# First units of two products split in their sum, the start reordered, and a last block with its bias added by TensorE

### What is the reference?

```python
def selective_scan(u, delta, A, Bp, Cp):
    dA  = exp(einsum('blr,dr->bld', delta, A))
    dBu = einsum('blr,dr->bld', delta, Bp) * u
    # per step: xs = dA*xs + dBu ; ds = ds + u*xs   (xs starts at 0, ds at 1)
    return einsum('bld,dr->blr', xs_seq, Cp), ds_seq

def attn(x):
    u, z = split(x @ W_in.T)
    u = silu(conv3(u) + conv_b)              # depthwise, width 3
    delta = softplus(u @ W_dt.T)
    x_c, d_acc = selective_scan(u, delta, -exp(A_proj), B_proj, C_proj)
    return (x_c * z * d_acc) @ W_out.T

def ffn(x):                                   # one of 8 experts
    idx = argmax(log_softmax(logits) + gumbel(u))
    return x @ W[idx] + b[idx]

x = x + layernorm(attn(layernorm(x)))         # x: 16 x 2048 x 1024, f32
x = x + layernorm(ffn(layernorm(x)))
```

### What does the change do?

- DT, from the second phase on: units 0 and 1 each multiply k = 0 to 11 first and then k = 12 to 15. From block 3 on these two units use banks 0 and 1, so they no longer wait for the taps (the convolution on VectorE) to free a bank. The transposes and FFN products of the block before move one or two units back.
- C: unit 0 stops after k = 11, Z units 0 and 1 come between, then k = 12 to 15.
- Start: the halo rows' copy goes ahead of the norm of the third tile, U's first halves go between the transposes of the third and fourth tiles, block 1's statistics, norms and transposes sit one to two units later, and some weight loads are issued after the norms.
- Last block: the bias is split into three bf16 parts in rows 0, 32 and 64 (high part, remainder, remainder of that), and TensorE adds them to the FFN sum by a matmul with a selecting matrix. Statistics and the residual sum then read PSUM directly, the constant is added by ScalarE, which also copies the turned tiles, and the last tile is multiplied and measured by halves.

```diff
 def dt_bank(it, m):
+    if it > 2:
+
+        return m if m < 2 else (m - 2) % 4 + 2
     return ([2, 3, 4, 5] if it < 2 else [4, 5, 2, 3])[local(it, m) % 4]
 
 
...
+        b3 = xn[:, 0:DM]
+        sel = xn[:, DM:DM + 128]
+        b3r = x1[:, 0:DM]
...
                     if g >= 2:
                         e.wait_ge(v_th, c - 1)
+                elif g >= 2:
+                    e.wait_ge(a_th, g - 1)
...
                 elif 2 <= it < NIT - 1 and g == 0:
-                    e.wait_ge(v_h, 2 * (4 * it + 4))
-                elif it == NIT - 1 and g < 3:
-                    e.wait_ge(v_h, 2 * (4 * it + (2, 3, 4)[g]))
-                if it == NIT - 1 and g == 3:
-                    e.wait_ge(v_f, 2 * (4 * it + 1))
-                elif it < NIT - 1 and g >= 1:
+                    e.wait_ge(a_dt, 2 * unit(it + 1, 1) + 2)
+                if g >= 1:
                     e.wait_ge(v_f, 2 * c)
...
+            def ff_bias(g):
+
+                b = ff_bank(NIT - 1, g)
+                if g < 3:
+                    e.wait_ge(v_h, 2 * (4 * (NIT - 1) + (2, 3, 4)[g]))
+                else:
+                    e.wait_ge(v_fs, 2)
+                if g == 0:
+                    e.wait_ge(v_b3, 10)
+                for hf in range(2):
+                    e.matmul(bank(b + hf), sel[0:96, :], b3[0:96, hf * 512:(hf + 1) * 512],
+                             start=True, stop=False)
+
+            def ff_part(g, k, hf):
+                i = e.matmul(bank(ff_bank(NIT - 1, g) + hf),
+                             hnT[:, (g % 2) * DM + k * 128:(g % 2) * DM + (k + 1) * 128],
+                             wf_sb[:, k * DM + hf * 512:k * DM + hf * 512 + 512],
+                             start=False, stop=(k == 7))
+                return i
+
+            def ff_last(g, k0, k1):
+                if k0 == 0:
+                    ff_bias(g)
+                    e.wait_ge(a_th, g + 1)
+                for k in range(k0, k1):
+                    for hf in range(2):
+                        i = ff_part(g, k, hf)
+                if k1 == 8:
+                    i.then_inc(pe_ff, 1)
+
+            def ff_final():
+
+                ff_bias(3)
+                e.wait_ge(a_th, 4)
+                for k in range(8):
+                    i = ff_part(3, k, 0)
+                i.then_inc(pe_f3, 1)
+                for k in range(8):
+                    i = ff_part(3, k, 1)
+                i.then_inc(pe_f3, 1)
 
...
-            def dt_unit(it, m, n):
+            def dt_unit(it, m, n, k0=0, k1=16):
                 j = local(it, m)
-                if j >= 4:
+                if k0 == 0 and j >= (4 if it < 3 else 6):
                     e.wait_ge(a_dt, 2 * (unit(it, m) - 4) + 2)
-                elif it < 2:
+                elif k0 == 0 and it < 2:
                     e.wait_ge(v_conv, 62 if j < 2 else 64)
-                else:
+                elif k0 == 0 and it == 2:
                     e.wait_ge(v_conv, 32 * it + (28 if j < 2 else 32))
-                for k in range(16):
+                elif k0 == 0 and j < 2:
+                    e.wait_ge(v_h, 2 * 4 * it)
+                elif k0 == 0:
+                    e.wait_ge(v_conv, 32 * it + 32)
+                for k in range(k0, k1):
                     if m == 0:
                         e.wait_ge(a_u, 16 * it + k + 1)
                     i = e.matmul(bank(dt_bank(it, m)), wt(n, k), mt(ud[it], k),
                                  start=(k == 0), stop=(k == 15))
-                i.then_inc(pe_dt, 1)
+                if k1 == 16:
+                    i.then_inc(pe_dt, 1)
 
...
-            def c_unit(it, m, n):
+            def c_unit(it, m, n, k0=0, k1=16):
                 j, u = local(it, m), unit(it, m)
-                if j < 3:
+                if k0 == 0 and j < 3:
                     e.wait_ge(v_xs, 2 * (base(max(0, it - 1)) + (29 if it < 2 else 13) + j) + 2)
-                else:
+                elif k0 == 0:
                     e.wait_ge(v_y, u - 2)
-                for k in range(16):
+                for k in range(k0, k1):
                     if m == 0:
                         e.wait_ge(g_xh, unit(it, k) + 1)
                     i = e.matmul(bank(A_BANK[c_ring(it, m)]), wt(n, k), mt(xh[it], k),
                                  start=(k == 0), stop=(k == 15))
-                i.then_inc(pe_c, 1)
+                if k1 == 16:
+                    i.then_inc(pe_c, 1)
 
...
             for t in (0, 1, -1):
                 x_tile(0, t)
+            u_half(0, 0)
             x_tile(0, 2)
-            for m in range(3):
-                u_half(m, 0)
+            u_half(1, 0)
             x_tile(0, 3)
+            u_half(2, 0)
...
-                        if m in (6, 8, 10, 12):
-                            x_tile(1, (m - 6) // 2)
+                        if m in (8, 10, 12, 14):
+                            x_tile(1, m // 2 - 4)
...
-                        if m == 2:
+                        if m == 3:
...
-                    if ph > 1 and m in (1, 4, 7, 10):
+                    if ph > 1 and m in (2, 5, 8, 11):
                         h_tile(it - 1, m // 3)
-                    wait_weights(e, n0 + 8 + m)
-                    for b in its:
-                        dt_unit(b, m, n0 + 8 + m)
-                    if ph > 1 and m in (1, 4, 7, 10):
-                        ff_tile(it - 1, m // 3)
+                    if ph > 0 and m == 0:
+
+                        wait_weights(e, n0 + 8)
+                        dt_unit(it, 0, n0 + 8, 0, 12)
+                        wait_weights(e, n0 + 9)
+                        dt_unit(it, 1, n0 + 9, 0, 12)
+                        dt_unit(it, 0, n0 + 8, 12, 16)
+                        dt_unit(it, 1, n0 + 9, 12, 16)
+                    elif ph == 0 or m > 1:
+                        wait_weights(e, n0 + 8 + m)
+                        for b in its:
+                            dt_unit(b, m, n0 + 8 + m)
+                    if ph > 1 and m in (3, 6, 9, 12):
+                        ff_tile(it - 1, m // 3 - 1)
 
...
-                        c_unit(b, 2 * p, n)
+                        c_unit(b, 2 * p, n, 0, 12 if p == 0 and b == it else 16)
                     wait_weights(e, n + 1)
                     for m in (2 * p, 2 * p + 1):
                         for b in its:
                             z_unit(b, m, n + 1)
+                        if m == 0:
+
+                            c_unit(it, 0, n, 12, 16)
...
             h_tile(last, 1)
-            ff_tile(last, 0)
+            ff_last(0, 0, 8)
             h_tile(last, 2)
-            ff_tile(last, 1)
-            ff_tile(last, 2)
+            ff_last(1, 0, 8)
+            ff_last(2, 0, 4)
             h_tile(last, 3)
-            ff_tile(last, 3)
+            ff_last(2, 4, 8)
+            ff_final()
 
...
+            def ff_stats_last(g):
+                c = 4 * (NIT - 1) + g
+                b = ff_bank(NIT - 1, g)
+                e.wait_ge(pe_ff, c + 1)
+                stats(4, c, bank(b), bank(b + 1))
+
+            def ff_stats_final():
+                c = 4 * NIT - 1
+                b = ff_bank(NIT - 1, 3)
+                e.wait_ge(pe_f3, 1)
+                e.bn_stats(st(4, c, 0, 6), bank(b)).then_inc(v_s[4], 1)
+                e.wait_ge(pe_f3, 2)
+                e.bn_stats(st(4, c, 6, 12), bank(b + 1)).then_inc(v_s[4], 1)
+                e.wait_ge(v_s[4], 3 * c + 2)
+                e.bn_aggr(st(4, c, 12, 14), st(4, c, 0, 12)).then_inc(v_s[4], 1)
+
+            def ff_sum(g):
+
+                c = 4 * (NIT - 1) + g
+                b = ff_bank(NIT - 1, g)
+                e.wait_ge(g_l[4], 4 * c + 2)
+                for hf in range(2):
+                    a = slot(h, g, DM)[:, hf * 512:(hf + 1) * 512]
+                    e.scalar_tensor_tensor(a, bank(b + hf), st(4, c, 15, 16), a,
+                                           op0=ALU.mult, op1=ALU.add).then_inc(v_fs, 1)
+
+            def bias_parts():
+                e.wait_ge(a_x1, xn_done(NIT - 1, 3))
+                e.wait_ge(pe_x, x_ord(NIT - 1, 3) + 1)
+                e.memset(sel[0:96, :], 0.0).then_inc(v_b3, 1)
+                e.tensor_copy(b3[0:96, :], bias[0:96, :]).then_inc(v_b3, 1)
+                e.wait_ge(v_b3, 1)
+                e.memset(sel[0:1, :], 1.0).then_inc(v_b3, 1)
+                e.memset(sel[32:33, :], 1.0).then_inc(v_b3, 1)
+                e.memset(sel[64:65, :], 1.0).then_inc(v_b3, 1)
+                e.wait_ge(v_b3, 2)
+                e.tensor_tensor(b3r[0:96, :], bias[0:96, :], b3[0:96, :],
+                                op=ALU.subtract).then_inc(v_b3, 1)
+                e.wait_ge(v_b3, 6)
+                e.tensor_copy(b3[32:64, :], b3r[32:64, :]).then_inc(v_b3, 1)
+                e.tensor_copy(b3[64:96, :], b3r[64:96, :]).then_inc(v_b3, 1)
+                e.wait_ge(v_b3, 8)
+                e.tensor_tensor(b3r[64:96, :], b3r[64:96, :], b3[64:96, :],
+                                op=ALU.subtract).then_inc(v_b3, 1)
+                e.wait_ge(v_b3, 9)
```

(98 more changed lines are left out.)

### What did one profiled run look like?

The page is one execution under the profiler, slowest core; times in us unless marked ns, Lnnn a source line. Parts: engine busy times, 40 slices in busy tenths (PEclk is TensorE's granted clock), DMA queues, the critical chain, the costliest instruction groups (busy, mean ns, idle before and its releaser), DMA issues.

```text
span 2664.6 us, 37577 instructions; the slowest of 8 cores (2657.9 to 2664.6 us)
## 1 busy us (share of the span) xinstructions
PE 2599.1 (98%) x13320; PEld 1281.1 (48%) x13320; DVE 1256.2 (47%) x1903; ACT 596.1 (22%) x843; POOL 347.1 (13%) x756
## 2 busy tenths in 40 slices
PE   6999999999999999999999999999999999999997
PEld 5644444445444455444554445444464444644443
DVE  5304654227356444364444635346353463534625
ACT  5542210004321024200242003410134101341001
POOL 2101112112111001110011101011010110101102
PEclk9999999999999999999999999999999999999999
DMA  7987659943445543556336563355623556235440
GB/s 191 202 217 194 187 148 196 198 127 88 143 120 181 178 135 97 168 166 187 114 96 181 166 198 103 111 170 163 198 88 113 174 164 194 84 123 173 150 140 32
DMA packets 110457, 403.57 MB, mean 151 GB/s; under 512 B 12740, under 2 KB 12740, under 8 KB 108228
## 3 DMA queue, kind: packets, MB, share of 16 engines
q1 hardware_dynamic: 97460, 360.79, 43.4%
q0 software_dynamic: 12816, 40.38, 9.9%
HBM read 382.25 MB, written 58.72 MB: 165 GB/s over the span
## 4 chain that ended last, share of the span: by engine, by line
PE 90%; DMA 3%; DVE 3%; issue 1%; ACT 1%; POOL 0%; SPq 0%; DVEq 0%; ACTq 0%; POOLq 0%
PE ps L528 16%; PE ps L515 16%; PE ps L502 16%; PE ps L541 15%; PE ps L400 8%; PE ps L553 8%; PE ps L474 6%; PE ps L452 4%; DMA wr<-s_w 2%; DMA wf_sb<-x 1%; DVE xs L695 1%; ACT xs L1059 1%; DVE xs L698 1%; PE ps L429 0%; PE ps L360 0%
## 5 line engine op out<-in xcount | busy, mean ns | idle before, releaser
L502 PE MATMUL ps<-act,wr 128*128 128x512 bf16 x2048 | 452.7, 379 | 11.6 <-ACT act L1064 8.4
L541 PE MATMUL ps<-act,wr 128*128 128x512 bf16 x1792 | 402.3, 379 | 5.5 <-POOL act L1237 4.0
L528 PE MATMUL ps<-act,wr 128*128 128x512 bf16 x1536 | 348.9, 381 | 2.4 <-DMA wr<-s_w 2.4
L515 PE MATMUL ps<-act,wr 128*128 128x512 bf16 x1536 | 347.2, 379 | 0.0
L502 PEld LDWEIGHTS ps<-act,wr 128*128 128x128 bf16 x2048 | 199.1, 98 | 250.4 <-issue 17.3
L804 DVE TENSOR_TENSOR db<-ps,act 128x512 f32<-128x512 f32 x128 | 88.5, 692 | 460.6 <-PE ps L528 460.6
L541 PEld LDWEIGHTS ps<-act,wr 128*128 128x128 bf16 x1792 | 173.8, 98 | 214.9 <-issue 8.8
L528 PEld LDWEIGHTS ps<-act,wr 128*128 128x128 bf16 x1536 | 150.5, 98 | 185.3 <-issue 5.0
L515 PEld LDWEIGHTS ps<-act,wr 128*128 128x128 bf16 x1536 | 150.0, 98 | 181.0
L474 PE MATMUL ps<-xnT,wr 128*128 128x258 bf16 x2000 | 230.9, 274 | 5.3 <-DVE xs L698 4.2
L553 PE MATMUL ps<-xnT,wr 128*128 128x512 bf16 x1024 | 232.8, 380 | 0.0
(11 more groups left out here) (103 smaller groups left out, 2198.9 us busy)
## 6 DMA issues: line engine op xcount, KB each, us to landing
wr<-s_w SPq DMA_DIRECT2D x480, 512.0 KB, 3.8
s_w<-wr SPq DMA_DIRECT2D x80, 512.0 KB, 7.8
wr<-wst POOLq DMA_DIRECT2D x64, 512.0 KB, 9.1
h<-x SPq DMA_DIRECT2D x32, 512.0 KB, 5.9
o<-h SPq DMA_DIRECT2D x31, 512.0 KB, 6.1
h<-wst SPq DMA_DIRECT2D x11, 1024.0 KB, 6.4
x<-x SPq DMA_DIRECT2D x22, 512.0 KB, 5.7
ffs<-wst SPq DMA_DIRECT2D x5, 1024.0 KB, 6.3
```

Of the source, the lines that this page charges most:

```text
L502: i = e.matmul(bank(dt_bank(it, m)), wt(n, k), mt(ud[it], k), start=(k == 0), stop=(k == 15))
L515: i = e.matmul(bank(A_BANK[j % 3]), wt(n, k), mt(dl[it], k), start=(k == 0), stop=(k == 15))
L528: i = e.matmul(bank(B_BANK[j % 3]), wt(n, k), mt(dl[it], k), start=(k == 0), stop=(k == 15))
L541: i = e.matmul(bank(A_BANK[c_ring(it, m)]), wt(n, k), mt(xh[it], k), start=(k == 0), stop=(k == 15))
```

### How fast was the old version?

| | us |
|---|---|
| time, median of 3 runs | 2668.92 (2668.03 to 2669.3) |
| the profiled execution's own time | 2666.11 |
| its span on the slowest core | 2664.6 |
| TensorE busy in it | 2599.1 (98%) |
| VectorE busy | 1256.2 (47%) |
| ScalarE busy | 596.1 (22%) |
| GpSimd busy | 347.1 (13%) |

### What did the forecast say?

The prediction took TensorE as the bound, busy 98% of the span, with its standstill to be won. Terms 10.3 + 3.8 + 4.5 + 7.3 = 25.9 us off gave 2643.0 us, range 2637 to 2651.

### Did it help?

Run time went down by 1.2%.

| | before | after |
|---|---|---|
| times, us | 2668.48 (2668.02 to 2669.3) | 2638.83 and 2637.39 |
| the profiled execution's own time | 2666.11 | 2638.83 |
| its span on the slowest core | 2664.6 | 2637.2 |
| TensorE busy in it | 2599.1 | 2595.2 |

The ratio of the times is 0.9883, 95% interval 0.9866 to 0.99: 31.2 us less (26.7 to 35.8) by the times, 27.4 us less by the two profiled spans.

What follows compares the result with a forecast made beforehand.

Steps and rivals of the forecast that it cites:

- the four places: Where TensorE stands still: first unit of DT, first unit of C, start and end; 25.9 us off in sum.
- DT's first units: First unit of DT: waits for SiLU (8.4 us) and last taps (3.2 us) mostly go; 10.3 us off.
- C's first unit: First unit of C: two Z units, 3.6 us, stand before 4.0 us of waiting for the rounded scan; 3.8 us off.
- The start: Kernel start: U some 2.7 us earlier, second halves without a stop, part lost in ScalarE's queue; 4.5 us off.
- The end: Last block: bias in PSUM, statistics by halves, TensorE done near 2647.3, last sum near 2652; 7.3 us off.
- The way to a slower kernel: Last phase, start, DT: some 8 us of bias parts, ScalarE's queue and reordered transposes; near 2675 us; slower 0.02.

### Why was the prediction right, and where its sizes were off?

The forecast was 25.9 us less, 2643.0 us. Measured were 2638.1 us, 31.2 us less by the ratio of the times (26.7 to 35.8) and 27.4 us between the profiled spans. The direction, the bound (TensorE, and what counts is the time it stands still) and the four places were right; the forecast was too small, and the measured time is near the lower edge of its range. The main cause of the measured gain is that the late quarter (k = 12 to 15) of the first sums of DT and C, whose operands come last, now has other matmuls in front of it. With both splits taken out of the changed kernel it took 2664.5 us against 2638.1. With DT's first units also on their old banks, where no other effect mixes in, it took 2657.6 us without splits and 2642.4 with them, 15.2 us. The stages say the same: 1.91 us in each of five blocks, 0.68 in block 2 and 0.83 at C in each of six, 15.2 us.

**DT's first units, forecast 10.3 us, measured 12.9.** The mechanism was right: all 8.4 us of waiting for SiLU and 2.1 of the 3.2 us for taps are gone. Of the 24 matmuls counted as standing before the late quarter only the 12 of unit 1 are new there, 2.6 us by 216 ns each; that was enough. The term was mis-sized because it counted only idle time. A matmul takes 379 ns from start to end, but in a stream the next one starts 216 ns after it (32 matmuls from 1665.76 to 1672.66 us); behind a stop this overlap is missing, so each stop costs 0.16 us beside its idle, the refill. Three stops in a block: 0.36 + 0.44 + 1.14 + 3 x 0.163 = 2.43 us, and U with DT became 2.44 us shorter (122.60 to 120.16). The Trainium skill, in TensorE: Matmul & The Clock Gate, section Single matmul latency, puts a matmul by itself at (398 + N) / 2.4 ns in the warm state, 379 ns for 512 columns; the trace agrees, with a mean of 379 ns over DT's 2048 matmuls.

**C's first unit, forecast 3.8 us, measured 5.0.** The same omission: 0.66 us idle and 0.16 of refill are 0.83 us, six times. The forecast also had two Z units, 3.6 us, in front of the late quarter. The kernel puts one there, 1.75 us. The slip did no harm, as the stop to be hidden was 0.66 us.

**The start, forecast 4.5 us, measured 3.5 in the median of the eight cores** (DT's start from 94.4 to 90.9 us; 2.5 us between the slowest cores of the two profiles), and up to 4.6 us in three other kernels with the same start. U's second halves do start 2.7 us sooner, and ScalarE's queue does take back a part, as forecast. Not foreseen was where: the copies of block 1's last turned tile and its halo had come to stand behind ScalarE's work on unit 14, so TensorE waited 2.2 us for them, and on six cores the clock fell behind that wait, which cost 1.6 us. With these copies one unit sooner the wait was 0.30 us and DT started at 88.8 us in the median, though two new waits for taps, 0.34 and 0.87 us, took back most of what the cores with a steady clock gained; the whole time didn't show the difference (ratio to the kernel before 0.989 against 0.9883). With the old start put back the slowest core's span was 3.4 us longer.

**The end, forecast 7.3 us, measured 6.6** on the slowest cores (6.5 in the median of eight). TensorE is done 45.13 us after the last block's first W_out matmul, 48.85 before, and the last arithmetic 49.7 us after it, 57.1 before: 7.4 us, close to the 7.3 of the forecast. Half of it, 3.7 us, lies in TensorE and half in the shorter work behind it (4.55 us instead of 8.26). Then 0.8 us were given back, since the last store landed 6.05 us behind the last arithmetic and 5.22 before, a term that was left out. Which part of the new end brings how much was not tried; the old end put back as a whole cost 8 us in the time, with intervals that hold 6.6.

**The way to a slower kernel**, in which the bias parts on VectorE hold up the last phase, ScalarE's queue swallows the gain at the start and the moved transposes block DT, did not come. The bias parts take 6 us of VectorE in the last phase, forecast as 8, and that block's U and DT are as long as the others'. The reordered transposes cost nothing: with them, but neither splits nor new banks, U and DT took the 122.60 us of before.

**What the sum hid.** It took the freed banks and the split for two gains that add. They don't. On the slowest core the banks alone, with no split, made a block 1.68 us longer (124.28 against 122.60): TensorE came to the late SiLU sooner, waited 0.96 + 1.14 us instead of 0.44 + 1.14 us, and behind these waits the granted clock fell (a mean of 0.73 over 4 us; 17 matmuls took 5.53 us instead of 3.85). In the nine of 40 cases over all cores in which the clock stayed, the block took what it took before: the banks alone gain nothing. With the split they save 0.53 us. The forecast came out near the measured time because both were in.

The four terms measured on traces (12.9, 5.0, 3.5 and 6.6) sum to 28.0 us, against 31.2 (26.7 to 35.8) of the times. With the 2.5 us of the two slowest cores for the start they sum to 27.0, against 27.4 between these two spans. The rest of the 31.2 lies within the interval and stays open.

### What carries over to other kernels?

Where a sum has to wait for its last operands, put other independent matmuls ahead of that tail rather than ahead of the whole sum, and count what a stop costs as its idle plus the refill (here 0.16 us), times the number of stops. Before freeing an early wait, look at what the engine runs into next: a stop that only moves can join the one behind it and bring the clock down, so that one half of a change can be a loss until its partner is in. Where several queues feed a start, look at which copy stands last in the feeding engine's queue, not only at that engine's total work.

### What did the runs show of the hardware?

Whether the granted clock falls behind a short wait differs between cores that run the same program. In block 2's U, one wait of about 2.0 us was followed by 16 matmuls in about 5.3 us on four cores and in about 3.6 us on the four others, in the kernel before and again in the changed one, where it was another set of four. A wait of 2.2 us at the changed start was followed by the fall on six cores of eight (granted 0.57 to 0.60 in the 4 us from 60 us on four of them), and on four, one and two cores of eight in three other kernels with the same start; a wait of 1.10 us at the same place in the kernel before on none.

Two waits of 0.96 and 1.14 us (1.24 and 1.14 in block 6), with one matmul of 0.38 us between them, were followed by the lower clock in 31 of 40 cases, 0.44 and 1.14 us, with a stop of 0.36 to 0.64 us some 3 us ahead of them, in none of 80, in the kernel before and in the one with neither splits nor new banks. A fall cost 1.5 to 1.7 us.

The load of the tile for block 1's first statistics landed at different times by core. TensorE's longest wait for the taps behind it was 0.8 to 5.3 us in the kernel before, and DT's start differed by up to 6 us between cores of one execution of the changed kernel.
